# Fourteen products of constants on TensorE ahead of three stages of a mixture-of-experts and attention block

### Which function is being tuned?

```python
x = x + 0.5 * ffn(layernorm(x), wg, W, b)
x = x + attn(layernorm(x), Wq, Wkv, Wo)
x = x + 0.5 * ffn(layernorm(x), wg, W, b)

def ffn(x, wg, W, b):                      # top-1 router, capacity C = T // E
    probs = softmax(xt @ wg); idx = argmax(probs)
    mask = one_hot(idx); locations = cumsum(mask) - mask
    mask = mask * (locations < C); gate = sum(probs * mask)
    exp_in = einsum('tec,th->ech', dispatch, xt)
    exp_out = einsum('ech,efh->ecf', exp_in, W) + b
    return einsum('tec,ecf->tf', combine, exp_out)
```

### What does the change do?

The function `warm` makes `n` products of the bf16 identity with a broadcast of ones, each 128 by 128 by 512, into a PSUM bank whose content is no longer needed or not needed yet. It is called with n = 14 at three places: in both feed-forward layers after a wait for all scatters, ahead of the first turn of the slots, and in the projection after a wait for the gathers of block 0, ahead of the first turn there. Nothing reads what they write.

```diff
+WARM = 14
...
+def warm(pe, m, bank, n):
+    for _ in range(n):
+        pe.matmul(bank, m.ident_b[:, :], m.ones_b[:, :].unsqueeze(1).to_broadcast([P, BT, P]), start=True, stop=True)
...
+            pe.wait_ge(scattered, 16 * TILES)
+            warm(pe, m, pos[:, :, :], WARM)
             turn_slots(0)
             for u in range(HALVES):
                 if u + 1 < HALVES:
...
+            pe.wait_ge(x_in[0], 16 * BT)
+            warm(pe, m, bank[0][:, :].rearrange("p (a t) -> p a t", t=P), WARM)
             turn(0)
             pe.wait_ge(m.w_loaded, 16 * 3)
             for j in range(BLOCKS):
```

### What did one profiled run look like?

One profiled execution on the slowest core, in us unless ns is written; L12 is line 12 of the kernel. 1 busy time (PEld: TensorE's weight loads), 2 busy tenths in 40 slices (PEclk: granted clock), 3 DMA queues, 4 the chain that ended last, 5 costly groups with the idle time before them and its releaser, 6 DMA issues. The chain is left out here.

```text
span 1194.4 us, 35820 instructions
## 1 busy us (share of the span) xinstructions
PE 1025.4 (86%) x14800; PEld 499.2 (42%) x14800; DVE 880.5 (74%) x2392; ACT 724.6 (61%) x947; POOL 317.4 (27%) x466
## 2 busy tenths in 40 slices
PE   4548487887999999999999999999999999986293
PEld 2337233332444543544444444444454353463172
DVE  5416356778999999999999999999999990064143
ACT  4435354343776777767767767777777779615261
POOL 2730766221111210311210212211121121134645
PEclk9769699897999999999999999999999999998697
DMA  9464276235330320331220142041033000064352
GB/s 339 149 202 151 77 228 223 101 117 156 78 151 5 87 59 7 85 80 24 71 77 8 41 102 47 16 105 34 5 89 79 22 13 13 7 191 145 113 171 75
DMA packets 88783, 111.78 MB, mean 94 GB/s; under 512 B 30895, under 2 KB 72901, under 8 KB 88334
## 3 DMA queue, kind: packets, MB, share of 16 engines
q1 hardware_dynamic: 80256, 91.26, 25.9%
q0 software_dynamic: 6144, 16.28, 4.0%
q10 hardware_dynamic: 2220, 1.96, 0.6%
HBM read 58.56 MB, written 47.33 MB: 89 GB/s over the span
## 5 line engine op out<-in xcount | busy, mean ns | idle before, releaser
L1113 ACT ACTIVATE at_e<-at_s 128x1024 f32<-128x1024 f32 (+3 forms) x640 | 538.0, 895 | 206.1 <-PE at_s L1267 205.9
L594 DVE TENSOR_REDUCE pm<-at_b 128x1 f32<-128x512 f32 x714 | 469.0, 686 | 27.4 <-PE at_b L583 25.4
L583 PE MATMUL at_b<-k,q 96*32 96x512 bf16 (+3 forms) x4704 | 382.2, 352 | 14.4 <-DVE pm L595 5.0
L1267 PE MATMUL at_s<-q,k 99*32 99x512 bf16 (+3 forms) x5120 | 351.3, 348 | 4.8 <-ACT at_e L1113 3.4
L1240 PE MATMUL at_o<-at_e,v 128*32 128x512 f32 (+3 forms) x2560 | 298.6, 529 | 0.0
L1088 POOL TENSOR_SCALAR_AFFINE_SELECT at_e<-at_e 128x256 f32<-128x256 f32 x256 | 102.5, 406 | 595.2 <-ACT at_e L1113 592.1
L583 PEld LDWEIGHTS at_b<-k,q 96*32 96x32 bf16 x4704 | 130.9, 95 | 255.5 <-DVE pm L594 116.8
L595 DVE CUSTOM_DVE_ANT_0 at_junk<-at_b,maskneg 128x128 bf16<-128x128 f32 (+1 forms) x462 | 220.7, 485 | 17.3 <-issue 13.1
L1267 PEld LDWEIGHTS at_s<-q,k 99*32 99x32 bf16 x5120 | 137.8, 97 | 121.8 <-ACT at_e L1113 39.2
L1240 PEld LDWEIGHTS at_o<-at_e,v 128*32 128x32 f32 x2560 | 81.1, 110 | 43.2 <-ACT osb L1104 4.4
L405 POOL DMA_INDIRECT slots<-X,slot x64 | 62.7, 980 | 46.6 <-DVE slot L362 19.0
(11 more groups left out here) (118 smaller groups left out, 792.1 us busy)
## 6 DMA issues: line engine op xcount, KB each, us to landing
slots<-empty SPq DMA_DIRECT2D x16, 520.0 KB, 7.5
f_xe<-slots SPq DMA_DIRECT2D x14, 520.0 KB, 8.6
q_parts<-pr_parts SPq DMA_DIRECT2D x8, 768.0 KB, 3.7
q<-q_parts SPq DMA_DIRECT2D x32, 192.0 KB, 3.3
k_parts<-pr_parts SPq DMA_DIRECT2D x8, 768.0 KB, 4.9
k<-k_parts SPq DMA_DIRECT2D x32, 192.0 KB, 3.4
f_we<-w_t SPq DMA_DIRECT2D x2, 2048.0 KB, 14.3
slot_rows<-f_ye SPq DMA_DIRECT2D x16, 256.0 KB, 2.1
```

The lines of the kernel that those rows point to most:

```text
L583: last = pe.matmul(bank[q:q + cols, 0:width], m.Q[s][0:ROWS, w, h, t % BT * P + q:t % BT * P + q + cols], m.K[s][0:ROWS, c, h, 0:width], s ...
L594: return nc.vector.tensor_reduce(out, bank[:, 0:width], AX.X, ALU.max)
L1113: nc.scalar.activation(ex[n % ERING][:, 2 * half:2 * half + 2, off:WIN], score[half][:, :, off:WIN], ACT.Exp).then_inc(exp_done, 1)
L1267: last = pe.matmul(score[half][k:k + COLS, h, off:WIN], K[s][:, kb // BT, hh, key:key + COLS], Q[s][:, w, hh, off:WIN], start=True, stop=True)
```

### What were the times without the change?

| what | value |
|---|---|
| median of 3 runs | 1197.45 us (1195.93 to 1199.22) |
| time of the profiled execution | 1196.15 us |
| span of its profile | 1194.4 us |
| mean granted clock of TensorE | 0.943 of full speed |
| TensorE busy, products | 1025.4 us (86%) |
| VectorE, ScalarE, GpSimd busy | 880.5, 724.6, 317.4 us |

### What did the forecast say?

The prediction took TensorE, at its lower clock after three pauses, as the engine the next work waits for. Gains of about 4 us, with 0.3 allowed back, gave 1193.7 us, range 1190.8 to 1197.0 (8 in 10).

### What happened to the run time?

The edit hardly moved the run time (-0.18%).

The changed kernel takes 1194.76 us in the median of 22 runs (1192.27 to 1197.12), the kernel before 1196.36 us in 22 runs beside them (1194.12 to 1201.58). The ratio is 0.9982, with a 95% interval of 0.9974 to 0.9990: 0.18% faster, or 2.1 us, with an interval of 1.2 to 3.1 us. Its profiled execution took 1196.05 us.

What follows compares the result with a forecast made beforehand.

Steps and rivals of the forecast that it cites:

- over 0.3% faster: Whole kernel: the outcome class given chance 0.50, against 0.45 for within 0.3% and 0.05 for slower.
- The projection, counted with 2.5 us: Start of the projection: products fit in the pause; if the clock holds over 1.5 to 2.5 us idle, nearly 2.5 us won.
- Layer 0, counted with 1.4 us: Layer 0's first turns and first eight products: of 2.7 us lost at the low clock, about 1.4 us won.
- The cost: Layer 0: clock rises after 3 to 5.5 us; the 14 products end up to 1.7 us later than turns could start.
- Layer 1, counted with 0.2 us: Layer 1: smaller loss, as GpSimd's 32 scatters start long after the first results; 0.2 us won.
- The stages behind, counted with 0.3 us taken back: Stages after the three places: they should take back little of the gain; 0.3 us allowed.

### Why the direction was right and the gain half of what was forecast

The forecast was 1193.7 us, 3.75 us under the 1197.45 us that three runs of the kernel before had given; measured were 2.1 us (1.2 to 3.1) under the 1196.36 us of 22 runs. The direction, the range and the mechanism were right: TensorE comes out of the pause at its lower clock, and products of constants in the pause raise it. The gain was half of the forecast one, and over 0.3% faster, to which it gave the best chance, did not come. That the forecast time lies within 1.1 us of the measured one is in part luck, as the time that it started from was 1.1 us too high.

The main cause of the gain, as far as the runs show one, is the higher clock at the start of the projection. With the products ahead of the projection alone the kernel took 0.9988 of the time before (0.9979 to 0.9996), 1.4 us less, and the first turn of the projection took 1.09 us instead of 1.97, at a granted clock of 1.00.

**The projection, counted with 2.5 us.** This is the term that was mis-sized most. The forecast took it that the clock would hold over the idle time behind the 14 products, and so win 0.9 us at the first turn and 1.6 us at the first 32 products by the weights. By the averages of the traces 0.6 us of the 2.5 was won: the second part never, and the first in three of the four traces with 14 products there (in the other, with the later loads of layer 1 held back, the turn took 1.97 us as before). In all four traces the clock fell again near the start of the 32: 0.4 and 3.2 us ahead of it in two, 0.4 us behind it in the two others. They took 5.10, 5.42, 5.34 and 5.34 us, much as without products (5.23, 4.94 and 5.59). Ahead of them TensorE has little to do: it waits for ScalarE's normalisation, turns for 1.09 us, and waits another 1.21 us for a copy. With 22 products ahead of the turn and 5 in the wait behind it, the granted clock was 1.00 from the rise to the end of the 32 products, these took 3.64 us, and the stretch from the moments of block 0 to its first query part fell from 14.75 to 13.39 us. So in that execution the fall of the clock is what kept that part away; the timed runs (0.9978 of the time before, with the 14 alone 0.9982) are too coarse to show it.

**Layer 0, counted with 1.4 us.** Between the two profiled executions it was 1.09 us: from the issue of the slots' load to the last bias addition, 41.77 to 40.68. But the kernel before had a late rise in its trace, and its first eight products took 3.69 us; in two other kernels without products there they took 3.23 and 2.55 us, and the stretch 41.35 and 40.89 us. The cost was sized well: the rise came 3.5 to 5.8 us after the first of the 14 products (forecast with 3 to 5.5), and they delayed the first turn by 0.7 to 1.9 us (forecast with up to 1.7). Three traces without products give 41.34 us on average (40.89 to 41.77), five with them 40.96 (40.59 to 41.43). By this estimate the gain is some 0.4 us, less than the spread of either group, and with layer 0's products alone the timed runs could not tell it from nothing (0.9993, from 0.9977 to 1.0009). The step that failed was to price the loss from one execution.

**Layer 1, counted with 0.2 us.** It gave nothing: from the issue of its slots' load to the end it took 64.41, 64.26 and 64.52 us without products, 64.75, 64.39 and 64.27 with 14. GpSimd's chain of 32 scatters sets the end, and it starts 15.5 to 15.8 us after the issue of the slots' load with products or without. It moved when the later loads of slots were held back until three result rows were made (12.94 us, and 0.9966 of the time before), while TensorE had about 1.7 us of slack: with 28 products instead of 14 the first result came 3.0 us later and the end 1.05 us.

**The stages behind, counted with 0.3 us taken back.** In the profiled execution the start of the attention took back 1.49 us, since the clock rose there at 294.8 us (294.0 before) although the work began 2.2 us earlier. The stretch from its first to its ninth exponential grew in all eight traces with the time at the lower clock (7.69 us with 2.3 us at the lower level, 9.30 with 5.6). Whether the change brings that on is open: the three traces without products in the projection had 7.69, 7.81 and 8.45 us, the five with them 8.30 to 9.30.

The clock's changes do not follow the work closely. From the first of the added products to the rise it took 2.7 to 5.8 us in the traces. The Trainium skill, on the page "TensorE: Matmul & The Clock Gate", Part 1 (What's actually happening), says of the window by which activity is watched that "it doesn't reset when your kernel starts", so that the point of the rise varies. The traces agree that it does. The page puts this variation at about half a microsecond either way; the spread here, 2.7 to 5.8 us, is wider.

What stays open: by the averages of the traces the change gains about 0.9 us (0.4 in layer 0, and 0.6 in the projection, from 15.73 us without products to 15.13 with 14, less 0.1 in layer 1), where the timed runs say 2.1 (1.2 to 3.1). Each trace is one execution, and the three places timed alone (0.8 us gained by layer 0, 1.4 us by the projection, and 1.4 us lost by layer 1) have intervals of about a microsecond or more either way and add up to 0.8 us. The loss with layer 1's products alone is clear of noise (0.2 to 2.6 us), though the stage itself took as long as without them; in its one trace 1.3 us more than elsewhere went between layer 0 and the projection. So a shift of that size from something else than these three stages is not excluded for the gain either. How much of the gain is layer 0's was not settled.

### What carries over to other kernels?

Products that hold the clock must reach up to the work they are for: look at every wait between them and the long products, not only at the first pause, and fill those too. Price a clock loss from several executions, since the place of the rise moves by microseconds, and check that TensorE leads the stage: in layer 1 its half-rate start cost nothing, as GpSimd began its scatters later anyway.

### What did the runs show of the hardware?

In the projection of the changed kernel the clock fell at 134.4 us, although TensorE had not been idle throughout: it had worked 1.09 us between 131.5 and 134. In two other kernels with 14 products there it fell 0.4 us after the 32 products had begun. At the start of the attention the clock stayed at its lower level from 288.2 to 294.5 us with TensorE busy all of that time.

After 14 to 18 us without a transfer to issue, GpSimd's first scatter of results in layer 1 came 3.1 us after the end of the first finished row where the later loads were held back, 5.4 to 5.9 us after it in six traces with the slots' loads under way, and 3.6 us after it where that row came 3 us later. A packet of an instruction queue moved about 2 us ahead of it each time.

The spells of low clock inside the projection go with larger differences than the change makes: from the first query part to the last copy of values it was 129.6 us with 3.4 us at the lower level, 131.7 with 6.8, and 135.0 with 13.7.
